# Where int32 feed-forward weights become bf16: gate and up cast on the way into SBUF, down cast to DRAM later

**Profile.** How to read it: one execution, slowest core, us unless ns; L and a number is a source line. 1 busy time by engine, 2 the same in 40 slices (tenths; PEclk the granted TensorE clock), 3 DMA queues, 4 the chain that set the end, 5 groups by cost and what they waited for, 6 DMA issues and landing times.

```text
span 1374.1 us, 14211 instructions; the slowest of 8 cores (1360.0 to 1374.1 us)
## 1 busy us (share of the span) xinstructions
PE 1228.6 (89%) x5583; PEld 564.8 (41%) x5696; DVE 323.5 (24%) x333; ACT 170.2 (12%) x175; POOL 95.8 (7%) x124
## 2 busy tenths in 40 slices
PE   6600998898599999999989999999999999999997
PEld 2200444444344444444434444444444444444443
DVE  3201346675421111111101101221212121201111
ACT  3101122221021111111100000011111111100000
POOL 1100004434200000000000000000000000000000
PEclk9855999899899999999999999999999999999999
DMA  7999248669531011110166667110111112066763
GB/s 229 126 119 145 85 135 199 161 143 219 162 130 45 33 42 36 34 44 34 60 230 183 183 215 217 59 47 31 47 31 46 31 46 77 4 214 217 211 203 117
DMA packets 56176, 157.69 MB, mean 115 GB/s; under 512 B 6256, under 2 KB 6256, under 8 KB 54768
## 3 DMA queue, kind: packets, MB, share of 16 engines
q1 hardware_dynamic: 54960, 137.91, 31.7%
q0 software_dynamic: 1152, 18.88, 11.1%
HBM read 154.67 MB, written 39.85 MB: 142 GB/s over the span
## 4 chain that ended last, share of the span: by engine, by line
PE 79%; DMA 9%; another core or an unknown queue 5%; issue 3%; DVE 2%; POOL 1%; ACT 1%; SPq 0%; DVEq 0%; POOLq 0%; ACTq 0%
PE pp L356 47%; PE pp L421 23%; PE pp L311 7%; DMA xb<-u_main 3%; DMA uf<-ut_pre 2%; DMA x_s<-xb 1%; DMA xt_s<-xs 1%; DMA wd<-wd_s 1%; DVE u_lo L506 1%; ACT u_hi L435 0%; PE pp L330 0%; SPq L181 0%; DVE stat L517 0%; PE pp L340 0%
## 5 line engine op out<-in xcount | busy, mean ns | idle before, releaser
L356 PE MATMUL pp<-X,wgu 128*128 128x512 bf16 x3009 | 662.1, 380 | 3.3
L356 PEld LDWEIGHTS pp<-X,wgu 128*128 128x128 bf16 x3072 | 301.1, 98 | 362.2 <-issue 1.8
L421 PE MATMUL pp<-wd,hh_hi 128*128 128x512 bf16 x752 | 226.3, 381 | 6.9 <-DMA wd<-wd_s 6.1
L421 PE MATMUL pp<-wd,hh_lo 128*128 128x512 bf16 x754 | 226.3, 380 | 0.7
L311 PE MATMUL pp<-u_hi,w_hi 128*128 128x512 bf16 x247 | 97.5, 395 | 93.1 <-DVE u_lo L506 92.7
L534 DVE TENSOR_TENSOR hhf<-g_sb,pp 128x1024 f32<-128x1024 f32 x48 | 58.6, 1221 | 470.0 <-PE pp L356 470.0
L421 PEld LDWEIGHTS pp<-wd,hh_hi 128*128 128x128 bf16 x768 | 75.3, 98 | 97.6 <-issue 7.7
L421 PEld LDWEIGHTS pp<-wd,hh_lo 128*128 128x128 bf16 x768 | 75.4, 98 | 91.6 <-issue 1.7
L311 PE MATMUL pp<-u_lo,w_hi 128*128 128x512 bf16 x252 | 99.5, 395 | 0.7 <-issue 0.2
L311 PE MATMUL pp<-u_hi,w_lo 128*128 128x512 bf16 x253 | 99.5, 393 | 0.4 <-issue 0.2
L448 ACT ACTIVATE g_sb<-pp 128x1024 f32<-128x1024 f32 x48 | 49.2, 1024 | 377.2 <-PE pp L356 377.2
(11 more groups left out here) (37 smaller groups left out, 327.5 us busy)
## 6 DMA issues: line engine op xcount, KB each, us to landing
wd<-wd_s SPq DMA_DIRECT2D x192, 256.0 KB, 3.2
wgu<-wgu_s SPq DMA_DIRECT2D x48, 512.0 KB, 3.8
wgu_s<-wgu POOLq DMA_DIRECT2D x24, 512.0 KB, 18.6
uf<-ut_pre SPq DMA_DIRECT2D x16, 512.0 KB, 11.1
uf<-ut_main SPq DMA_DIRECT2D x16, 512.0 KB, 4.6
xb<-u_main SPq DMA_DIRECT2D x16, 512.0 KB, 8.6
x_s<-xb SPq DMA_DIRECT2D x16, 512.0 KB, 9.3
xb<-x_s SPq DMA_DIRECT2D x16, 512.0 KB, 6.1
```

Source lines behind the costliest of these rows:

```text
L356: t = e.matmul(gu_bank(m, j), wgu[i % NW][:, o:o + P], x_rhs(j % 2, dc, lo), start=dc == 0 and lo == 0, stop=dc == DC - 1 and lo == 1)
L421: t = e.matmul(dn_bank(m, p, 2 * c + half), h[:, o:o + P], wd[w % NWD][:, half * 512:(half + 1) * 512], start=hc == 0 and i == 0, stop=hc ...
```

**Starting point.**

| what | before |
|---|---|
| time, median of 3 runs (lowest to highest) | 1375.69 us (1373.78 to 1384.39) |
| profiled execution, its own time | 1375.67 us |
| its span, slowest core | 1374.1 us |
| PE busy, share of the span | 1228.6 us, 89% |
| gate and up matmuls, L356 | 662.1 us for 48 chunks, idle before them 3.3 us |
| down matmuls, L421 | 226.3 + 226.3 us; 6.1 us waiting for DMA wd<-wd_s |
| cast wgu_s<-wgu, GpSimd's queue | 24 x 512 KB, 18.6 us from issue to landing (median) |
| load wgu<-wgu_s, SyncE's queue | 48 x 512 KB, 3.8 us from issue to landing |
| DMA | 157.69 MB, HBM read 154.67 MB |

**Task.**

```python
lam = sigmoid(einsum('btd,nd->btn', u, Wl) + bl)     # u: (4, 4096, 1024), N = 256
Bu  = einsum('btd,nd->btn', u, Wb)
h_t = lam_t * h_{t-1} + Bu_t                         # scan over t
x   = layernorm(u + einsum('btn,dn->btd', H, Wc) + u * Dp)
gate = x @ (w_gate / 127).T                          # int32 weights, HIDDEN = 3072
up   = x @ (w_up / 127).T
out  = layernorm(x + (silu(gate) * up) @ (w_down / 127).T)
```

**Modification.** The DRAM copy `wgu_s` is gone. GpSimd's queue loads each gate and up chunk from the int32 input straight into `wgu`, casting on the way, in both macro tiles: the first three at steps 26, 28 and 30, the others as buffers come free. The 12 down casts move from the projection steps into the first gate and up stretch, one behind each of the loads of chunks 8 to 19. SyncE's queue has no gate and up loads any more, and GpSimd's layernorm work of the second layernorm stands between the loads of the two macro tiles.

```diff
@@ sync @@
-                if S_FF - 4 <= s < S_FF - 4 + NW:
-                    i = s - (S_FF - 4)
-                    e.wait_ge(d_c[i % 4], 16 * (i // 4 + 1))
-                    e.dma_start(out=wgu[i][:, :], in_=wgu_s[i]).then_inc(d_wgu[i], 16)
             for m in range(NM):
-                for hc in range(HC):
-                    i = m * HC + hc
-                    if i < NW:
-                        continue
-                    if m == 0:
-                        e.wait_ge(d_c[i % 4], 16 * (i // 4 + 1))
-                    e.wait_ge(s_gu, 4 * (i - NW + 1))
-                    e.dma_start(out=wgu[i % NW][:, :], in_=wgu_s[hc]).then_inc(d_wgu[i % NW], 16)
                 for p in range(NPASS):
                     for hc in range(HC):
                         w = (m * NPASS + p) * HC + hc
                         if m == 0 and p == 0 and hc % 2 == 0:
-                            c = HC + hc // 2
+                            c = hc // 2
                             e.wait_ge(d_c[c % 4], 16 * (c // 4 + 1))
@@ gpsimd @@
                 if c >= 4:
                     e.wait_ge(d_c[c % 4], 16 * (c // 4))
-                if c < HC:
-                    e.dma_start(out=wgu_s[c], in_=wgu_h[c]).then_inc(d_c[c % 4], 16)
-                else:
-                    h = 2 * (c - HC)
-                    e.dma_start(out=wd_s[h:h + 2].rearrange("h p d -> (h p) d"),
-                                in_=wd_h[h:h + 2].rearrange("h p d -> (h p) d")).then_inc(d_c[c % 4], 16)
+                h = 2 * c
+                e.dma_start(out=wd_s[h:h + 2].rearrange("h p d -> (h p) d"),
+                            in_=wd_h[h:h + 2].rearrange("h p d -> (h p) d")).then_inc(d_c[c % 4], 16)
+
+            def load_gu(i):
+
+                if i >= NW:
+                    e.wait_ge(s_gu, 4 * (i - NW + 1))
+                e.dma_start(out=wgu[i % NW][:, :], in_=wgu_h[i % HC]).then_inc(d_wgu[i % NW], 16)
...
-            n_cast = 0
             for s in range(S_END):
-                if s >= 1 and n_cast < HC + HC // 2:
-                    cast(n_cast)
-                    n_cast += 1
+                if S_FF - 6 <= s < S_FF - 6 + 2 * NW and s % 2 == 0:
+                    load_gu((s - S_FF + 6) // 2)
...
-            for c in range(n_cast, HC + HC // 2):
-                cast(c)
-            for g in range(NQ):
-                rstd_of(NQ + g)
+            for i in range(NW, HC):
+                load_gu(i)
+                if i >= HC - HC // 2 - 4 and i < HC - 4:
+                    cast(i - (HC - HC // 2 - 4))
+            for m in range(NM):
+                for g in range(m * NQ // NM, (m + 1) * NQ // NM):
+                    if m == 0 and g == 2:
+                        for i in range(HC, HC + NW):
+                            load_gu(i)
+                    rstd_of(NQ + g)
+                if m + 1 < NM:
+                    for i in range((m + 1) * HC + NW, (m + 2) * HC):
+                        load_gu(i)
```

More of the change, by code:

```diff
@@ L48, in build_nc @@
     out_h = nc.dram_tensor("out", [TL, D], F32, kind="ExternalOutput").ap()
-    wgu_s = nc.dram_tensor("wgu_s", [HC, P, 2 * D], BF16).ap()
     wd_s = nc.dram_tensor("wd_s", [HC, P, D], BF16).ap()
```

**After the run.** The edit saved 5.2% of the run time.

The median of three runs is 1306.50 us (1304.94 to 1306.97) against 1375.69 us: ratio 0.9479, 95% interval 0.9415 to 0.9542. The profiled execution's span is 1303.4 us on its slowest core, against 1374.1 us.

A forecast was written before the change was run, and what follows sets the result against it. The prediction took the casts to bound the kernel where the change acts first, between 59 and 138 us. From 1375.7 us it took 70 and 15, about 1290 us, and predicted 1289 us, range 1270 to 1308.

The forecast's parts named there:

- The main cause: Projections, 59 to 138 us: casts bound the kernel; without them TensorE's hole shrinks to 3 to 8 us, about 70 saved.
- the opening: Start of the kernel, up to 59 us: 17 us of TensorE's idle stays, mostly.
- half of the idle among the rows: Between 210 and 378 us, casts compete with row traffic; TensorE idles 11.8 and 19.8 us, half counted as saved, 15 us.
- The wait for down weights: At the first down weights: TensorE's 6 us wait stays, nothing expected from it.
- The added loads: Gate and up: int32 weights read on every use; load plus down cast, 11 us, fits into 13.8 us; nothing on path.
- The way to 1520 us: Gate and up: casting loads of 18.6 us each, one after the other, lose 230 us; about 1520 us; slower: 0.05.

**Why the prediction was right, and where it was wrong.**

**The main cause, forecast right.** In the kernel before, 19 casts of 512 KB ran back to back between 34 and 138 us, four under way, and a 512 KB quarter of u that TensorE needed took 64.7 us to land. TensorE waited 92.7 us for the split of u, 75.6 us in one piece. The prediction gave 70 us for closing that hole, with 3 to 8 us left of it; it closed wholly, the waits fell by 75.6 us to 17.1 us, and what is left lies in the opening, as forecast. (The prediction gave the casts' share of the DMA time, 82.2%, and the 64.7 us for 59 to 138 us; they were read from 34 to 138 us. From 59 us on the share is 81.1%, and the three quarters issued then land in a median of 33.0 us.) That the casts made the hole is shown from both sides: putting only the 12 down casts back beside the projections, with gate and up still loaded directly, gave 1351.5 us and a wait of 44.8 us; keeping every cast and copy of the kernel before, but starting at step 17 instead of step 1 and issuing those left after the steps one per gate and up chunk, gave 1315.2 us. So it is the place and the pace of the casts that moved the time of this change, and hardly that the weights skip the copy in DRAM. The same late start without the pace gave only 1358 to 1367 us: the train of casts then held up a gate and up load, and a store ahead of it, and TensorE waited 53.2 us for the load. The change escapes that because its down casts come one at a time, each behind a gate and up load.

**The step that failed: half of the idle among the rows, 15 us.** The prediction put the waits at the transposes, between 210 and 378 us of the kernel before, down to the casts' traffic, and counted half of TensorE's idle time there as saved. Those waits fell by only 4.6 us (30.1 to 25.5 us). The row loads did become faster, 8.6 to 4.9 us to landing, but for that very reason GpSimd waited less for them (45.5 us became 13.9 us) and multiplied row tiles at the moment of VectorE's normalisation, which it had released itself. 9 of 16 normalisations then took 2.75 to 3.57 us instead of 0.81 us; it had been 2 of 16. With a wait that holds the multiply until the normalisation is over, and nothing else changed, all 16 took 0.81 us, these waits fell to 10.4 us and the kernel took 1292.7 us, 13.8 us less than the change and close to the 1289 us forecast. A gain of the expected size was there, and was given back to a collision of two instructions neither of which the change edits. That the casts' traffic made the waits of the kernel before is not shown by a run of its own; the two collisions there account for some 5 us of the 30.1 us (an estimate: 3.41 less 0.81 us, twice).

The Trainium skill's page "SBUF — State Buffer", section "Who interferes with whom", says that VectorE, in modes that use two ports, and GpSimd share one pair of SBUF ports, and that the one that issues second blocks until the first is done. The trace agrees: the normalisation that started 0.14 us behind a multiply of 2.34 us took 2.75 us.

**The wait for down weights: said to stay at 6 us, measured 13.1 us** (7.1 to 12.3 us over the eight cores). Three casting loads for the second macro tile now run in the down passes, beside loads of down weights that TensorE needs at once. Issuing them two passes later moved some 5 us of waits with them and left the total at 12.5 us. A small term, which the prediction put at nothing.

**The added loads: nothing on the path in gate and up, right.** A casting load into SBUF landed in 5.2 us in the median and 15.7 us at most, with three buffers giving some 27 us, and TensorE was busy without a pause from 700 to 1216 us, the second gate and up stretch included. The way to 1520 us, by loads of 18.6 us one after the other, was priced from casts of which four were under way at once; a down cast issued alone behind a load takes 7.3 us in the median.

**The sum.** Forecast 85 us off, measured 69 us by the medians, 70.7 us by the spans. Against the forecast the hole gave 5.6 us more, the rows 10.4 us less, the down weights 7.0 us less; 2.5 us more are not in TensorE's waits, and their cause stays open. The time lies inside the stated range of 1270 to 1308 us by 1.5 us; that the larger gain at the hole made up for part of the rows and the down weights was luck.

**What to carry to other kernels.**

Transfers that are not urgent should be issued at the pace at which they are needed, one behind an event of the consumer, and not as many as their semaphores allow: here a train of casts held up the urgent loads beside it wherever it ran, and moving the train as it was only moved the hole. When a change makes a helper engine faster, compare the mean time of instructions that it did not touch, before and after; one that has grown tells of a collision that an order or a wait can take away. Price a wait by the chain that would take its place, not by the transfer that ends it now.

**What the runs showed of the hardware that was not expected.**

- How badly a load fares beside casts: 512 KB in 64.7 us (u) and 73.1 us (gate and up) beside casts four deep, against 5.5 and 3.8 us; ahead of the 73.1 us loads in their queue stood a 2 MB store that took 48.8 us, and the quarters of u were issued up to four in a row on one queue, so both times hold some waiting for what stood ahead. With the casts' packets a quarter as large it was 37.9 us. The Trainium skill's page "DMA: Bandwidth & Descriptors", section "Queues, rings and completion order", says that a DMA engine goes round the queues that have work and changes only when a whole packet is through. The direction agrees with it (64.7 to 37.9 us); packets a quarter as large left more than half of the time. Whether the profile's packets are those of the page, and whether the rest lies in the DMA engines of a core or in the memory that all eight cores read at once, no run here shows.
- A multiply of 2.34 us on GpSimd lengthened an 0.81 us instruction on VectorE to 2.75 us. With the multiply held back, it ran into the split of u instead: that split's mean grew from 1489 to 1889 ns over 13 instructions from 100 to 330 us, and TensorE's waits for it from 17.1 to 19.5 us, little beside the 15.1 us that its waits at the transposes fell.
